# A recommendation tower on eight cores: block 0 of the pair products multiplied and transposed tile by tile, twice as many constant matmuls before it, one halving less, a later third layer, and fewer gaps between the last gathers

## The chip, the cores and the metric

The kernel runs on the 8 cores of one Trainium2 chip. Every core does the same program on its own 256 of the 2048 samples; the cores exchange nothing. The metric is the device time of the slowest core, in microseconds (us). The kernel before takes 58.33 us, the median of three runs (58.22 to 58.49).

## The reference

```
e = stack([tbl_f[ids[:, f]] for f in range(32)], axis=1)        # (2048, 32, 16)
z = sum(e[:, row, :] * e[:, col, :], axis=2)                    # all 496 pairs of fields
h = concatenate([z, dense_ctx], axis=1)                         # (2048, 496 + 16)
h = maximum(h @ W_top1 + b_top1, 0)                             # 512 wide
h = maximum(h @ W_top2 + b_top2, 0)                             # 256 wide
y = h @ W_top3                                                  # (2048, 1)
```

All is float32. Eleven tables have 1000 rows, eight 1250, and thirteen 12500 or 125000; a row has 16 numbers.

## The kernel before

**Layout.** A core's 256 samples are two tiles (t = 0 and 1) of 128 samples, one sample to a partition. The 32 fields stand in `emb` in an order of their own: places 0 to 10 and 18 to 25 hold the 19 small tables, places 11 to 17 and 26 to 31 the 13 large ones. The 496 pair products, m(m-1)/2 of them ahead of field m, are cut into four blocks of 128 features (k = 0 to 3, the last with 112 products and 16 dense inputs). A block is complete with its last field: 16, 23, 28 and 31.

**Small tables.** Their rows never come by index. TensorE (PE) spreads the low seven bits of the ids over the partitions (L399), VectorE (DVE) and ScalarE (ACT) make one-hot matrices of them, PE multiplies these with the tables in SBUF (L414), and DVE picks among the 8 or 10 candidates that this leaves, bit by bit, with a predicated copy (`choose`, L307). ACT copies the picked rows to `emb` (`place`, L568). The five rounds of small tables are handled in turn; rounds 3 and 4 belong to places 18 to 25.

**Large tables.** GpSimd (POOL) issues 26 indirect gathers, one per large table and tile (L261), gather i = 0 to 25. The first 14 are places 11 to 17, tile 0 and tile 1 in turn; the next six are places 26 to 31 of tile 0, the last six the same of tile 1. Behind each gather but the last four POOL clears 448 columns of a scratch tensor (`spacer`, L273), and only this keeps it from the next gather.

**Products.** DVE multiplies each field m with all fields ahead of it (`pairs`, L316). `PAIR_STEPS` (L212) is the order: fields 1 to 19 for both tiles in one instruction, then 20 to 23 of tile 0, 20 to 23 of tile 1, 24 to 31 of tile 0, 24 to 31 of tile 1. DVE works in order. Between field 15 and field 17 it has, in this order: bit 3 of rounds 3 and 4, bit 2 of the same, field 16 of both tiles, bit 1, bit 0 (L378 to L382). Every third step waits for the one before it (`BREAK_EVERY`).

**Features.** PE sums the 16 terms of each product while it transposes: 16 transposes accumulate in one PSUM bank (`turn`, L458), ACT copies the bank to `feat` (`keep_feat`, L575), and PE multiplies it with the first weight (`layer_1`, L467). There are eight turns: (t, k) = (0,0), (1,0), (0,1), (1,1), (0,2), (0,3), (1,2), (1,3). PE works in order too; turn i+1 stands ahead of the first layer of turn i. A turn waits for the DVE step that completes its block (`paired`). Two turns of tile 1 have their terms summed on DVE first (`VECTOR_SUMS`): (1,2) is halved by one addition (L326), so that 8 transposes are left, and (1,3) is wholly summed in three reductions (L334, L324), so that one is left.

**Constant matmuls.** `stay_warm` issues 128x512 bf16 matmuls of ones (L422), 6 at the start and `WARM_LOOKED` = 5 between the last look-up and turn (0,0). Their results are not used.

**The end.** Behind turn (1,2) PE has, in this order: layer 2 of tile 0 (16 matmuls, L473), layer 1 of (1,2) (8, L467), layer 3 of tile 0 (4, L480), turn (1,3), layer 1 of (1,3), layer 2 of tile 1, layer 3 of tile 1. ACT copies the result of tile 0 to `y` (L610), and behind it the bank of turn (1,3) to `feat`.

Of the kernel before, what the change touches and what calls it, by code (L numbers as in the profile page):

```python
# [17 lines left out]


SPACER = 448  # L20
LAST_CLOSE = 4


# [8 lines left out]

TILE_BY_TILE = (20, 24)

VECTOR_SUMS = {(1, 2): 2, (1, 3): 16}

WARM_UP = 6
WARM_LOOKED = 5


def chosen_fields(sizes, dim):
# [18 lines left out]
def build(nc, ids_rows, ids_cols, tables, small_tbl, rounds, w1, w2, dense_t, consts, out):  # L60
# [8 lines left out]
    T = B // P  # L69
    L = len(tables)  # L70
# [24 lines left out]
    def last_field(k):  # L95

        return next(m for m in range(F) if pair_row(m + 1) >= min((k + 1) * P, NPAIR))
# [14 lines left out]
    with ctx:  # L112
# [41 lines left out]
        def bank(b):  # L154
            return wide[:, b * BANK:(b + 1) * BANK]
# [53 lines left out]


        bounds = (*TILE_BY_TILE, F)
        PAIR_STEPS = [(m, 0, T) for m in range(1, bounds[0])]  # L212
        PAIR_STEPS += [(m, t, t + 1) for a, b in zip(bounds, bounds[1:]) for t in range(T) for m in range(a, b)]

        BOTH = [k for k in range(KT) if last_field(k) < bounds[-2]]
        REST = [k for k in range(KT) if k not in BOTH]
# [37 lines left out]
        @block.gpsimd  # L254
        def _(pool):

            nc.gpsimd.iota(field_gap[:, :], pattern=[[1, S]], base=0, channel_multiplier=-1).then_inc(gap_ready, 1)

            def gather(t, f):
                c = T * S + t * L + f  # L260
                nc.gpsimd.indirect_dma_start(  # L261
                    out=emb[:, t, LARGE_PLACE[f] * D:(LARGE_PLACE[f] + 1) * D], out_offset=None, in_=tables[f],
                    in_offset=bass.IndirectOffsetOnAxis(ap=cols_i[:, c:c + 1], axis=0),
                ).then_inc(gathered[t][f], 16)

            pool.wait_ge(cols_in, 16)
            order = [(t, f) for f in range(EARLY) for t in range(T)]
            order += [(t, f) for t in range(T) for f in range(EARLY, L)]
            for i, (t, f) in enumerate(order):
                gather(t, f)  # L270

                if i < T * L - LAST_CLOSE:
                    nc.gpsimd.memset(spacer[:, i * SPACER:(i + 1) * SPACER], 0.0)  # L273

        @block.vector
        def _(dve):
# [17 lines left out]
            def choose(r, bit):  # L294

                n, h = rounds[r]
                step = choice_bits(r).index(bit)
                if step == 0:
                    dve.wait_ge(cand_ready, r + 1)
                else:  # L300

                    dve.wait_ge(halved[r], step)
                a, b = D << bit, min(h, 2 << bit) * D
                nb, ns, u = banks_of[r], slots_of[r], T * FIRST[r]
                mask = bits[:, bit, u:u + nb * ns].rearrange("p (b s) -> p b s", s=ns)
                cand = candidates(r)
                nc.vector.copy_predicated(  # L307
                    cand[:, :, :, 0:b - a], mask.unsqueeze(3).to_broadcast([P, nb, ns, b - a]), cand[:, :, :, a:b]
                ).then_inc(halved[r] if bit else chosen, 1)
# [57 lines left out]
            steps = iter(PAIR_STEPS)  # L367
# [5 lines left out]
                    choose(r, bit)  # L373
                    multiply(*next(steps))

            while (step := next(steps))[0] < last_field(0):
                multiply(*step)
            for bit in choice_bits(EARLY_ROUNDS):  # L378
                for r in range(EARLY_ROUNDS, len(rounds)):
                    choose(r, bit)  # L380
                if bit == 2:
                    multiply(*step)  # L382
            for step in steps:
                multiply(*step)

# [9 lines left out]
        def _(pe):  # L395
# [66 lines left out]
            def layer_1(t, k):  # L462


                cols = slice(t * P, (t + 1) * P)
                for n in range(N1):
                    last = nc.tensor.matmul(bank(n)[:, cols], w1_sb[:, k, n * P:(n + 1) * P], feat[:, k, cols],  # L467
                                            start=(k == 0 and t == 0), stop=(k == LAST), skip_group_check=True)
                    if k == LAST:
                        last.then_inc(sums1[t], 1)  # L470
# [44 lines left out]
            for i, k in enumerate(REST[:-1]):  # L515
                if i + 1 < len(REST) - 1:
                    turn(done + i + 1)
                pe.wait_ge(feat_ready, done + i + 1)
                layer_1(1, k)
            layer_3(0, bank(4)[0:1, 2 * P:3 * P], *[(h2_by["scalar"], N2)] * N2)  # L520
            turn(done + len(REST) - 1)
            pe.wait_ge(feat_ready, done + len(REST))
            layer_1(1, LAST)

# [15 lines left out]
        @block.scalar  # L540
        def _(act):

            act.dma_start(rows_i[:, :], ids_rows).then_inc(rows_in, 16)
            nc.scalar.activation(table_load[:, :], ones[:, 0:1], ACT.Abs)
            act.wait_ge(consts_in, 16)

            def make_onehot(j):

                fs = fields_of(j)
                n, before = len(fs) * B, made(j) - 1  # L550
                act.wait_ge(ids_spread, j + 1)
                if before:

                    act.wait_ge(onehot_by["scalar"], before)
                nc.scalar.activation(distance[:, 0:n], spread_bank(j)[:, 0:n], ACT.Abs, bias=minus_row_no  # L555
                                     ).then_inc(distance_ready, 1)
                act.wait_ge(distance_ready, before + 1)
                nc.scalar.activation(onehot[:, fs[0]:fs[-1] + 1, :].rearrange("p f b -> p (f b)"), distance[:, 0:n],  # L558
                                     ACT.Relu, bias=one, scale=-1.0).then_inc(onehot_by["scalar"], 1)

            def place(r):

                n, per_tile = rounds[r][0], banks_of[r] // T
                cand = candidates(r)
                act.wait_ge(chosen, r + 1)
                for t in range(T):
                    to = emb[:, t, PLACE[r] * D:(PLACE[r] + n) * D].rearrange("p (b s d) -> p b s d", d=D, s=slots_of[r])
                    nc.scalar.copy(to, cand[:, t * per_tile:(t + 1) * per_tile, :, 0:D]).then_inc(emb_ready, 1)  # L568

            def keep_feat(i):  # L570

                t, k = TURNS[i]
                rows = LAST_PAIRS if k == LAST else P
                act.wait_ge(turned_ready, i + 1)
                nc.scalar.copy(feat[0:rows, k, t * P:(t + 1) * P], TURN_BANKS[i % len(TURN_BANKS)][0:rows, 0:P]).then_inc(feat_ready, 1)  # L575

            def layer_1_out():

                for n in range(N1):
                    act.wait_ge(sums1[0], n + 1)  # L580
                    nc.scalar.activation(h1[:, n, 0:P], bank(n)[:, 0:P], ACT.Relu, bias=b1_sb[:, n:n + 1]
                                         ).then_inc(h1_by["scalar"], 1)

            def layer_2_out():

                act.wait_ge(sums2[0], 1)
                for m in range(N2):
                    nc.scalar.activation(h2[:, m, 0:P], bank(4)[:, m * P:(m + 1) * P], ACT.Relu, bias=b2_sb[:, m:m + 1]
                                         ).then_inc(h2_by["scalar"], 1)


            place_after = {5: 0, 6: 1, 7: 2}
            for j in range(GROUPS):
                if maker(j) == "scalar":
                    make_onehot(j)
                if j in place_after:
                    place(place_after[j])
            for r in range(EARLY_ROUNDS, len(rounds)):
                place(r)

            done = T * len(BOTH) + len(REST)
            for i in range(done):
                keep_feat(i)
            layer_1_out()
            keep_feat(done)
            layer_2_out()
            for i in range(done + 1, len(TURNS) - 1):
                keep_feat(i)
            act.wait_ge(sums3, 1)
            nc.scalar.copy(y[:, 0:P], bank(4)[0:1, 2 * P:3 * P]).then_inc(y_ready, 1)  # L610
            keep_feat(len(TURNS) - 1)

            for n in range(1, N1, 2):
                act.wait_ge(sums1[1], n + 1)
                nc.scalar.activation(h1[:, n, P:2 * P], bank(n)[:, P:2 * P], ACT.Relu, bias=b1_sb[:, n:n + 1]
                                     ).then_inc(h1_by["scalar"], 1)
            act.wait_ge(sums2[1], 2)
            nc.scalar.activation(h2[:, 1, P:2 * P], bank(4)[:, 0:P], ACT.Relu, bias=b2_sb[:, 1:2]  # L618
                                 ).then_inc(h2_by["scalar"], 1)
            act.wait_ge(sums3, 2)  # L620
            nc.scalar.copy(y[:, P:2 * P], turned[0][0:1, 0:P]).then_inc(y_ready, 1)  # L621
# [65 lines left out]
```

## Time and profile before

| | |
|---|---|
| median of 3 runs | 58.33 us (58.22 to 58.49) |
| the profiled execution, its own time | 58.13 us |
| its span, first to last instruction, slowest core (core 3) | 56.0 us |
| spans of the eight cores | 55.2 to 56.0 us |
| mean granted TensorE clock of the cores | 0.908 to 0.970 |
| busy on core 3: PE, DVE, ACT, POOL | 46.2, 35.8, 17.6, 38.0 us |

The profile is of one execution. Engines are PE (matmul), PEld (its weight loads), DVE, ACT, POOL and SP. In a group of instructions "x16" is their count, and what stands in square brackets is how long the engine was idle before them and what ended that. L458 is line 458 of the kernel above. PEclk is the TensorE clock that was granted: 1.00, or 9 in a row of digits, is full, and 0.50 or 5 is half of it. Times of two consecutive matmul groups overlap by some 0.16 us, since the end of a group is the end of its pipeline; where times are added, starts are subtracted from starts.

### The profile page before, as it was taken

To read this page: it belongs to the slowest core of one execution; us is meant where nothing else is said; L and a number is where in the kernel's file an instruction comes from. 1 tells how busy PE (TensorE), PEld (TensorE's weight loads), DVE (VectorE), ACT (ScalarE), POOL (GpSimd) and SP (SyncE) were. 2 spreads that over 40 slices of the span, in tenths; PEclk is the share of its full clock that TensorE was granted. 3 is DMA by queue.
4 is the path that set the end of the run, shared out by engine and by line. 5 is a ranking of instruction groups with operands and counts; after the bars stand their busy time and mean duration, and the time that the engine had idled before them with its cause. 6 is when DMAs were issued, how large, how long until landed. Compare 5 with 4: busy or idle time off the path is not lost.

```text
span 56.0 us, 886 instructions; the slowest of 8 cores (55.2 to 56.0 us)
## 1 busy us (share of the span) xinstructions
PE 46.2 (82%) x315; PEld 39.1 (70%) x315; DVE 35.8 (64%) x77; ACT 17.6 (31%) x45; POOL 38.0 (68%) x53
## 2 busy tenths in 40 slices
PE   4956599999999992008999999999999669979960
PEld 2304387997787950008999999999999469939910
DVE  1059900279599975968199999999552999925100
ACT  1905955418969600002110101010101801434040
POOL 2029988888899888898888988888977880000000
PEclk9999955799999999965555999999999999999999
DMA  0858999999610100010010000001000000000000
GB/s 0 68 32 219 241 281 331 317 319 285 151 3 6 18 6 6 0 6 6 6 12 2 4 6 6 6 6 17 0 6 6 6 6 6 0 0 0 0 0 0
DMA packets 2955, 3.35 MB, mean 60 GB/s; under 512 B 707, under 2 KB 2056, under 8 KB 2952
## 3 DMA queue, kind: packets, MB, share of 16 engines
q1 hardware_dynamic: 2100, 3.07, 20.9%
q0 software_dynamic: 832, 0.21, 5.3%
q8 instruction: 2, 0.03, 0.2%
q10 hardware_dynamic: 20, 0.02, 0.1%
q14 instruction: 1, 0.01, 0.1%
HBM read 3.30 MB, written 0.00 MB: 59 GB/s over the span
## 4 chain that ended last, share of the span: by engine, by line
POOL 58%; PE 14%; DMA 10%; issue 7%; DVE 3%; ACT 2%; POOLq 2%
POOL emb L261 38%; POOL spacer L273 19%; PE wide L473 7%; DMA cols_i<-in_ids_cols 5%; DMA emb<-in_tbl,cols_i 5%; PE wide L467 4%; DVE prod L326 2%; PE turned L458 2%; POOLq L112 2%; DVE prod L316 1%; PE wide L480 1%; PE turned L480 1%; ACT h L618 1%; ACT feat L575 0%; ACT y L621 0%
## 5 line engine op out<-in xcount | busy, mean ns | idle before, releaser
L261 POOL DMA_INDIRECT emb<-in_tbl,cols_i x26 | 27.0, 1039 | 7.3 <-issue 4.4
L316 DVE TENSOR_TENSOR prod<-emb 128x320 f32<-128x320 f32 (+24 forms) x43 | 21.8, 541 | 6.2 <-DMA emb<-in_tbl,cols_i 4.7
L458 PE MATMUL turned<-consts_sb,prod 128*128 128x128 f32 x72 | 11.5, 329 | 5.1 <-DVE prod L316 4.0
L458 PEld LDWEIGHTS turned<-consts_sb,prod 128*128 128x128 f32 x72 | 11.0, 207 | 5.8 <-DVE prod L316 4.5
L414 PE MATMUL wide<-tbl_sb,onehot 128*128 128x128 f32 (+1 forms) x76 | 12.2, 318 | 0.7 <-DMA tbl_sb<-in_small_tbl 0.7
L414 PEld LDWEIGHTS wide<-tbl_sb,onehot 128*128 128x128 f32 x76 | 10.8, 212 | 2.1 <-issue 1.0
L273 POOL MEMSET spacer<- 128x448 f32 x22 | 10.8, 489 | 0.0
L307 DVE COPY_PREDICATED wide<-bits,wide 128x128 f32<-128x128 int32 (+7 forms) x17 | 7.1, 450 | 5.0 <-PE wide L414 4.9
L467 PE MATMUL wide<-feat,w_sb 128*128 128x128 f32 x64 | 8.4, 277 | 0.4 <-ACT feat L575 0.4
L467 PEld LDWEIGHTS wide<-feat,w_sb 128*128 128x128 f32 x64 | 7.7, 192 | 0.5 <-ACT feat L575 0.5
L575 ACT COPY feat<-turned 128x128 f32<-128x128 f32 (+1 forms) x6 | 1.6, 266 | 11.3 <-PE turned L458 11.3
L555 ACT ACTIVATE distance<-turned,consts_sb 128x512 f32<-128x512 f32 (+1 forms) x6 | 3.9, 657 | 3.5 <-DMA consts_sb<-in_consts 2.1
L558 ACT ACTIVATE onehot<-distance,consts_sb 128x512 f32<-128x512 f32 (+1 forms) x7 | 4.8, 691 | 0.2
L568 ACT COPY emb<-wide 128x64 f32<-128x64 f32 (+3 forms) x10 | 1.5, 214 | 9.6 <-DVE wide L307 9.6
L473 PE MATMUL wide<-h,w_sb 128*128 128x128 f32 x32 | 4.0, 277 | 0.0
L399 PE MATMUL turned<-rows_low,select_row 19*128 19x256 bf16 x15 | 3.0, 290 | 1.1 <-DVE rows_low L284 0.6
L458 PE MATMUL wide<-consts_sb,prod 128*128 128x128 f32 (+1 forms) x32 | 3.9, 274 | 0.0
L473 PEld LDWEIGHTS wide<-h,w_sb 128*128 128x128 f32 x32 | 3.7, 192 | 0.0
L458 PEld LDWEIGHTS wide<-consts_sb,prod 128*128 128x128 f32 (+1 forms) x32 | 3.7, 184 | 0.0
L422 PE MATMUL wide<-const-bfloat16-1.0 128*128 128x512 bf16 x6 | 2.7, 626 | 0.8 <-PEq L679 0.8
L399 PEld LDWEIGHTS turned<-rows_low,select_row 19*128 19x128 bf16 x15 | 0.9, 94 | 3.1 <-DVE rows_low L284 1.5
L575 ACT COPY feat<-wide 128x128 f32<-128x128 f32 (+1 forms) x2 | 0.5, 266 | 4.8 <-PE wide L458 4.8
(36 smaller groups left out, 20.4 us busy)
## 6 DMA issues: line engine op xcount, KB each, us to landing
w_sb<-in_w SPq DMA_DIRECT2D x1, 1024.0 KB, 10.1
tbl_sb<-in_small_tbl SPq DMA_DIRECT2D x2, 256.0 KB, 5.2
w_sb<-in_w SPq DMA_DIRECT2D x1, 512.0 KB, 10.9
tbl_sb<-in_small_tbl SPq DMA_DIRECT2D x1, 480.0 KB, 6.6
emb<-in_tbl,cols_i POOLq DMA_INDIRECT x26, 2.5
tbl_sb<-in_small_tbl SPq DMA_DIRECT2D x1, 192.0 KB, 5.8
tbl_sb<-in_small_tbl SPq DMA_DIRECT2D x1, 160.0 KB, 6.6
consts_sb<-in_consts SPq DMA_DIRECT2D x1, 69.5 KB, 3.6
```

The lines of the kernel that those rows point to most:

```text
L261: nc.gpsimd.indirect_dma_start(out=emb[:, t, LARGE_PLACE[f] * D:(LARGE_PLACE[f] + 1) * D], out_offset=None, in_=tables[f], in_offset=bass. ...
L273: nc.gpsimd.memset(spacer[:, i * SPACER:(i + 1) * SPACER], 0.0)
L307: nc.vector.copy_predicated(cand[:, :, :, 0:b - a], mask.unsqueeze(3).to_broadcast([P, nb, ns, b - a]), cand[:, :, :, a:b]).then_inc(halve ...
L316: return nc.vector.tensor_tensor(prod[:, t0:t1, r:r + m, :], a, b, ALU.mult)
L399: last = nc.tensor.matmul(spread_bank(j)[:, i * B:(i + 1) * B], select_row[:, f:f + 1].to_broadcast([S, P]), rows_low[:, :], start=True, s ...
L414: last = nc.tensor.matmul(cand[:, t * (banks_of[r] // T) + b, s, :], onehot[:, f, t * P:(t + 1) * P], tbl_sb[:, OFF[f]:OFF[f] + WIDTH[f]], ...
L422: nc.tensor.matmul(into[:, :], ones[:, 0:P], ones, start=True, stop=True)
L458: last = nc.tensor.matmul(into[0:rows, 0:P], src[:, d, :] if terms > 1 else summed[:, :], ident, is_transpose=True, start=(d == 0), stop=( ...
L467: last = nc.tensor.matmul(bank(n)[:, cols], w1_sb[:, k, n * P:(n + 1) * P], feat[:, k, cols], start=(k == 0 and t == 0), stop=(k == LAST), ...
L473: return nc.tensor.matmul(into, w2_sb[:, k, m * P:(m + 1) * P], h1[:, k, t * P:(t + 1) * P], start=(k == 0), stop=(k == N1 - 1))
L555: nc.scalar.activation(distance[:, 0:n], spread_bank(j)[:, 0:n], ACT.Abs, bias=minus_row_no).then_inc(distance_ready, 1)
L558: nc.scalar.activation(onehot[:, fs[0]:fs[-1] + 1, :].rearrange("p f b -> p (f b)"), distance[:, 0:n], ACT.Relu, bias=one, scale=-1.0).the ...
```

## The change

Five edits. (1) `PAIR_STEPS` splits field 16, the last of block 0, into a step for tile 0 and one for tile 1; the first stands behind the bit-3 choices, the second behind the bit-2 choices. (2) `WARM_LOOKED` goes from 5 to 10. (3) Turn (1,2) is no longer halved on DVE: its 16 transposes all run on PE. (4) PE issues turn (1,3) ahead of layer 3 of tile 0, and ACT copies that turn's bank ahead of tile 0's result. (5) The spacer behind gathers 14, 16, 18 and 20 goes.

```diff
-VECTOR_SUMS = {(1, 2): 2, (1, 3): 16}
+VECTOR_SUMS = {(1, 3): 16}
-WARM_LOOKED = 5
+WARM_LOOKED = 10
+SPACED_ALL = 14

-        PAIR_STEPS = [(m, 0, T) for m in range(1, bounds[0])]
+        FIRST_TURNED = last_field(0)
+        PAIR_STEPS = [(m, 0, T) for m in range(1, FIRST_TURNED)]
+        PAIR_STEPS += [(FIRST_TURNED, t, t + 1) for t in range(T)]
+        PAIR_STEPS += [(m, 0, T) for m in range(FIRST_TURNED + 1, bounds[0])]

                 gather(t, f)
-                if i < T * L - LAST_CLOSE:
+                if i < SPACED_ALL or (i % 2 and i < T * L - LAST_CLOSE):
                     nc.gpsimd.memset(spacer[:, i * SPACER:(i + 1) * SPACER], 0.0)

-            while (step := next(steps))[0] < last_field(0):
+            while (step := next(steps))[0] < FIRST_TURNED:
                 multiply(*step)
             for bit in choice_bits(EARLY_ROUNDS):
                 for r in range(EARLY_ROUNDS, len(rounds)):
                     choose(r, bit)
+                if bit == 3:
+                    multiply(*step)
                 if bit == 2:
-                    multiply(*step)
+                    multiply(*next(steps))

+            turn(done + len(REST) - 1)
             layer_3(0, bank(4)[0:1, 2 * P:3 * P], *[(h2_by["scalar"], N2)] * N2)
-            turn(done + len(REST) - 1)

-            for i in range(done + 1, len(TURNS) - 1):
+            for i in range(done + 1, len(TURNS)):
                 keep_feat(i)
             act.wait_ge(sums3, 1)
             nc.scalar.copy(y[:, 0:P], bank(4)[0:1, 2 * P:3 * P]).then_inc(y_ready, 1)
-            keep_feat(len(TURNS) - 1)
```

## Rows read from the trace of the kernel before

**Rows 1.** The page: granted clock in 40 slices, the chain by engine, gather landing.
```profile
PEclk9999955799999999965555999999999999999999
...
POOL 58%; PE 14%; DMA 10%; issue 7%; DVE 3%; ACT 2%; POOLq 2%
...
emb<-in_tbl,cols_i POOLq DMA_INDIRECT x26, 2.5
```

**Rows 2.** Timeline of PE, core 3: start, duration (us), line, operation, operands.
```profile
20.07 1.25 PE L422 MATMUL turned<-const-bfloat16-1.0 128*128 128x512 bf16 x5
25.37 6.42 PE L458 MATMUL turned<-consts_sb,prod 128*128 128x128 f32 x32 [4.05 <-DVE prod L316]
...
32.52 1.97 PE L458 MATMUL wide<-consts_sb,prod 128*128 128x128 f32 x16
34.33 1.06 PE L467 MATMUL wide<-feat,w_sb 128*128 128x128 f32 x8
...
42.35 1.95 PE L467 MATMUL wide<-feat,w_sb 128*128 128x128 f32 x16
45.36 1.14 PE L458 MATMUL turned<-consts_sb,prod 128*128 128x128 f32 x8 [1.05 <-DVE prod L326]
46.33 1.95 PE L473 MATMUL wide<-h,w_sb 128*128 128x128 f32 x16
48.12 1.06 PE L467 MATMUL wide<-feat,w_sb 128*128 128x128 f32 x8
49.11 0.60 PE L480 MATMUL wide<-h,consts_sb 128*1 128x128 f32 x4
49.64 0.32 PE L458 MATMUL turned<-consts_sb,summed 128*112 128x128 f32 x1
50.31 1.16 PE L467 MATMUL wide<-feat,w_sb 128*128 128x128 f32 x8 [0.35 <-ACT feat L575]
```

**Rows 3.** Timeline of DVE, core 3.
```profile
21.66 0.66 DVE L316 TENSOR_TENSOR prod<-emb 128x480 f32<-128x480 f32 x1 [1.04 <-DMA emb<-in_tbl,cols_i]
22.24 1.95 DVE L307 COPY_PREDICATED wide<-bits,wide 128x384 f32<-128x384 int32 x4
24.62 0.69 DVE L316 TENSOR_TENSOR prod<-emb 128x512 f32<-128x512 f32 x1 [0.43 <-issue]
27.85 12.07 DVE L316 TENSOR_TENSOR prod<-emb 128x544 f32<-128x544 f32 x21 [1.47 <-DMA emb<-in_tbl,cols_i]
43.29 0.66 DVE L316 TENSOR_TENSOR prod<-emb 128x448 f32<-128x448 f32 x1 [1.08 <-DMA emb<-in_tbl,cols_i]
48.67 0.67 DVE L324 TENSOR_REDUCE summed<-prod 128x31 f32<-128x496 f32 x1
```

**Rows 4.** The same in narrow windows: first choices (bit 3), fields 22 and 23.
```profile
22.24 0.75 DVE L307 COPY_PREDICATED wide<-bits,wide 128x384 f32<-128x384 int32 x2
...
31.07 0.98 DVE L316 TENSOR_TENSOR prod<-emb 128x352 f32<-128x352 f32 x2
```

**Rows 5.** Timeline of PE, first two turns on cores 4, 5 and 6.
```profile
25.60 6.57 PE L458 MATMUL turned<-consts_sb,prod 128*128 128x128 f32 x32 [3.46 <-DVE prod L316]
...
25.42 5.48 PE L458 MATMUL turned<-consts_sb,prod 128*128 128x128 f32 x32 [2.44 <-DVE prod L316]
...
25.49 5.07 PE L458 MATMUL turned<-consts_sb,prod 128*128 128x128 f32 x32 [3.49 <-DVE prod L316]
```

**Rows 6.** Windows of PE, core 5: stretch, its length, PE busy (instructions), granted clock.
```profile
27.00:29.00 2.00, 2.00 (x12) 0.50 0.12 12
```

**Rows 7.** Timeline of POOL, core 3: gather 10, its spacer, gather 11, unspaced gather 23.
```profile
20.37 1.08 POOL L261 DMA_INDIRECT emb<-in_tbl,cols_i  x1 [0.17 <-issue]
21.45 0.49 POOL L273 MEMSET spacer<- 128x448 f32 x1
22.10 1.05 POOL L261 DMA_INDIRECT emb<-in_tbl,cols_i  x1 [0.16 <-issue]
...
42.08 0.95 POOL L261 DMA_INDIRECT emb<-in_tbl,cols_i  x1 [0.27 <-issue]
```

## Prediction, before the result was known

> **What bounds the kernel now.** I read the spans of the cores first: the slowest is core 3 with 56.0 us, in an execution of 58.13 us, so 2.13 us lie outside the span. The chain of waits comes next [rows 1]: 58% of it is POOL. The gathers follow one another without a pause, and the last ones decide when tile 1 can be finished. The timelines of PE and DVE show how the chain leaves POOL [rows 2, 3]. DVE has waited 1.08 us when gather 22 lets field 28 of tile 1 start at 43.29; this product and its halving let turn (1,2) start at 45.36, before which PE had been idle for 1.05 us. From there PE is the chain: 8 transposes, layer 2 of tile 0, layer 1, layer 3, turn (1,3), the copy on ACT, layer 1 at 50.31, and so on to the end.
>
> The second thing to see is that this 1.05 us is all the spare time PE has. From 25.37 to 44.3 it is never idle on core 3. Before 25.37 it was idle for 4.05 us, and the granted clock is down in the slices around there [rows 1]: the two turns that follow need 6.42 us for 32 transposes, where 16 at the full clock take 1.81 from start to start (34.33 - 32.52), so that 32 should take 2 x 1.81 + 0.16 = 3.78 [rows 2]. It is so on other cores: after 3.46, 2.44 and 3.49 us of idle, cores 4, 5 and 6 need 6.57, 5.48 and 5.07 [rows 5]. The half clock outlasts the idle time: core 5 is at 0.50 from 27 to 29, when PE has been at work again since 25.42 [rows 5, 6]. Losses on the four cores: 2.6, 2.8, 1.7, 1.3 us. Today they hurt little, because the next turn, (0,1), can't start before DVE has done field 23 of tile 0, at 31.07 + 0.98 = 32.05 [rows 4], and on core 3 PE comes to it at 32.52.
>
> **Field 16 by tile.** Field 16 now awaits gather 11, the one of tile 1, issued at 22.10, and starts at 24.62; gather 10, the one of tile 0, was issued at 20.37 [rows 7], and with the page's 2.5 to landing [rows 1] it is there at 22.9. With the bit-3 choices over at 22.24 + 0.75 = 22.99 [rows 4], field 16 of tile 0 runs from 23.05. Its price isn't in the trace: between 0.35 (half of 0.69 for both tiles [rows 3]) and 0.49 (half of 0.98, two one-tile steps that are wider [rows 4]); I take 0.4, from the nearer row, so 23.45. The bit-2 choices (1.95 - 0.75 = 1.2) end at 24.65, and field 16 of tile 1 at 25.05. The first turn thus starts at about 23.5 and not 25.37: 1.9 us earlier. The extra DVE instruction (0.1 at most beyond halving the work) is hidden, since field 17 waits for gather 13 until 27.85 in any case [rows 3]. That is the point that matters: **nothing from field 17 on comes earlier on DVE**, and turn (0,1) still waits until 32.1.
>
> **Ten constant matmuls.** Five take 1.25 [rows 2], so the five more end at 22.57 and not 21.32, before the first turn's 23.5: hidden, and PE's idle time there shrinks from 4.05 to about 1 us. On core 5, where the idle time is 2.44, they would end about when its products are ready, so at worst some tenths are added that the next gap absorbs.
>
> **The gap that this makes.** With the clock held, turn (0,0) takes 23.5 to 25.3, turn (1,0) to 27.1, layer 1 of (0,0) 0.9, to 28.0 or 28.2 with its pipeline. Then PE has nothing until 32.1: 3.9 us idle on core 3, and by the same shift (1.9 earlier, 1.3 to 2.8 quicker) 3.4 or more on the others. The idle time that the first two edits took from before the turns stands behind them, as long as it was. All four gaps of 2.44 to 4.05 that I list were followed by half clock. Now the half clock would fall on turns (0,1), (1,1) and (0,2), and behind those PE has no pause.
>
> **The rest of PE's work, at the full clock.** Turn (0,1) at 32.12 instead of 32.52. From its start to that of the last double layer 1 are 42.35 - 32.52 = 9.83, that double layer is 16 matmuls for 1.79 (48.12 - 46.33, same count and shape), so PE reaches turn (1,2) at 43.74 [rows 2]. **No halving**: DVE loses 1.2 us, and the turn has 16 transposes, 1.81 instead of 0.97 (46.33 - 45.36). Is the product there? Each spacer dropped replaces 0.49 + 0.16 by 0.27 before the next gather [rows 7]: 0.38 each, four of them 1.5. If the closer gathers stretch instead, it is 0; I take 1.5, since 0.95 for an unspaced gather is the row that shows one. Gather 22 then lands at 41.8 and field 28 is done at 42.4, 1.3 before PE comes. With nothing gained it would be 43.95, 0.2 late. DVE's last reduction moves from 49.34 by 1.2 and at least part of the second 0.9 to about 47.3, and turn (1,3) starts at 43.74 + 1.81 + 1.79 + 0.99 = 48.33; also covered, and without any gain on POOL it would be some 0.4 late.
>
> **Layer 3 later.** Turn (1,3) no longer waits behind 0.53 of layer 3 (49.64 - 49.11), which now fills the time until its bank is copied: 0.67 from turn to layer 1 (50.31 - 49.64), against 0.15 + 0.53. Layer 1 of (1,3) starts at 49.0 instead of 50.31 [rows 2]. The result of tile 0 is copied later on ACT, but before layer 2 of tile 1 asks for it. All behind 50.31 moves as one.
>
> So without any loss of clock: -1.62 (turn (1,2) earlier) + 0.84 (16 transposes) - 0.53 = **-1.3 us**, 56.8 against 58.13. PE bounds it, from 32.1 to the end.
>
> **The loss of clock.** At half clock PE does about half the work, and every microsecond lost behind 32.1 is on the path. The rows give its size: 1.3 to 2.8 us on the cores listed, two of the four above 2.5 [rows 2, 5]. The slowest core sets the time, so I take 2.7: 58.13 - 1.3 + 2.7 = **59.5 us**. The profiled execution was 0.2 below the median, which would make it 59.7; against that, the core with the worst clock needn't be the one with the longest span, and spans differ by 0.8 (55.2 to 56.0). I stay at 59.5. At the least every core loses 1.3: 58.1, 58.3 as a median. At most the low stretch of core 3 in the page, 5 slices of 1.4 us, falls wholly on work, half of 7 is 3.5: 60.3.
>
> The Trainium skill (TensorE: Matmul & The Clock Gate, in the section HAM oscillation) gives the penalty as the time at the low clock times one minus 1.2/2.4, half of it. By the rows core 3 loses 2.6 in the 5.6 us from 25.37 to the end of its low slices, a little under half; by the page's rule it would be 2.8, and the sum 0.2 higher.
>
> **Rivals.** *The clock holds or falls harmlessly.* Then PE is 1.3 us earlier, 56.8, as a median 57.0. For it: the gap follows 4.7 us of dense work, and the constant matmuls are more. Against it: before today's gaps stood dense work too, and a 2.44 us idle was enough. It decides as soon as no core shows 0.50 between 30 and 40 us. *Only a short fall.* All eight cores have the mildest case, 1.3 to 1.7: 58.3 to 58.7 as a median. Against it: two of the four rows have the long one, and one core in eight is enough. *The first turns don't come earlier.* If gather 10 or 9 lands late (its landings are known only as a median of 2.5 [rows 1]), the gap stays where it is and clock is lost where it costs little: about 57.3. It would have to happen on all cores. *The close gathers stretch.* Gathers 14 to 25 gain nothing; alone that costs 0.2 to 0.4 of the 1.3 (57.1 to 57.4), and beside a lost clock nothing.
>
> **Chances.** Forecast 0.60; clock holds 0.12; short fall 0.16, of which 0.09 within half a per cent and 0.07 above; first turns not earlier 0.05; gathers stretch with the clock held 0.04, of which 0.01 within; something worse than 60.3 0.03. Half a per cent, 58.04 to 58.62, is about what a measurement here can tell from no change. Faster 0.12 + 0.05 + 0.03 = 0.20, same 0.09 + 0.01 = 0.10, slower 0.60 + 0.07 + 0.03 = 0.70. The range takes in the short fall at its lower end and the long stretch at its upper: 58.2 to 60.3; left out are the faster cases, 0.20, and the worst.
>
> **What would show it.** Constant matmuls x10 ending near 22.5; the first transposes near 23.5 with under 1.5 us idle before them and 16 in about 1.8; then 3.4 to 4 us idle before turn (0,1) at 32.1, released by DVE L316; PEclk 5 in slices between 31 and 39 us; no idle time on PE before turn (1,2), and POOL gone from most of the chain. I am wrong if PEclk stays 9 there, if PE waits for DVE or a gather before turn (1,2), or if that gap is under 2.4 us.

## The result and the profile after

The changed kernel takes **60.02 us** (median of four runs, 59.74 to 60.24) against 58.27 us of the kernel before on the same chip; the ratio is **1.030, 95% interval 1.027 to 1.033**. It is slower, as forecast, and 60.02 lies in the range (58.2 to 60.3), half a microsecond above the 59.5. The number came out so near by two losses of which the prediction had only one, so its nearness is in part luck. An execution in which one die is over 1% longer than the other at a lower clock, or which is over 1.5% above the fastest of its kernel, is called slow; it counts in the medians and ranges given here and not in the ratios.

The spans of the cores, first to last instruction, with their mean granted clock, from the profile of the changed kernel:

```profile
core 0: 56.2 us, clock 0.970
core 1: 58.2 us, clock 0.971
core 2: 57.6 us, clock 0.941
core 3: 57.8 us, clock 0.970
core 4: 56.0 us, clock 0.970
core 5: 55.6 us, clock 0.939
```

Before, the cores lay within 0.8 us; now they lie 2.6 us apart, and cores 1 and 3 have the same clock as core 0. Something other than the clock separates them, and it is no accident of this execution: in all four, core 1 or core 3 is the slowest (57.9 to 58.4). The page of core 1, granted clock by slices and the chain by engine, answers to [rows 1]:

```profile
PEclk9999999999999999999999965799999999999999
...
PE 32%; POOL 23%; DVE 15%; DMA 9%; issue 8%; another core or an unknown queue 7%; ACT 2%; DVEq 0%
```

The half clock has moved from 24 to 31 us to three slices (33 to 38 us). POOL fell from 58% of the chain to 23%. And 7% of the chain, 4 us, has a releaser that the profile can't name.

Timeline of PE on core 1 of the changed kernel (line numbers are up to 7 higher than before: L465 is `turn`, L474 `layer_1`, L429 the constant matmuls), answering to [rows 2]:

```profile
21.47 2.35 PE L429 MATMUL turned<-const-bfloat16-1.0 128*128 128x512 bf16 x10
23.66 3.85 PE L465 MATMUL turned<-consts_sb,prod 128*128 128x128 f32 x32
27.35 1.06 PE L474 MATMUL wide<-feat,w_sb 128*128 128x128 f32 x8
32.49 2.61 PE L465 MATMUL wide<-consts_sb,prod 128*128 128x128 f32 x16 [4.09 <-DVE prod L320]
34.90 1.92 PE L474 MATMUL wide<-feat,w_sb 128*128 128x128 f32 x8
36.61 2.23 PE L465 MATMUL turned<-consts_sb,prod 128*128 128x128 f32 x16
...
39.57 1.96 PE L465 MATMUL turned<-consts_sb,prod 128*128 128x128 f32 x16
...
42.27 1.91 PE L465 MATMUL wide<-consts_sb,prod 128*112 128x128 f32 x16
44.01 1.06 PE L474 MATMUL wide<-feat,w_sb 128*128 128x128 f32 x8
46.24 1.16 PE L474 MATMUL wide<-feat,w_sb 128*128 128x128 f32 x8 [1.17 <-ACT feat L582]
47.23 1.96 PE L465 MATMUL turned<-consts_sb,prod 128*128 128x128 f32 x16
...
51.71 0.27 PE L465 MATMUL turned<-consts_sb,summed 128*112 128x128 f32 x1
51.91 0.60 PE L487 MATMUL wide<-h,consts_sb 128*1 128x128 f32 x4
52.44 1.16 PE L474 MATMUL wide<-feat,w_sb 128*128 128x128 f32 x8
```

The first two turns start at 23.66 and take 3.85 for 32 transposes, at the full clock. Then PE is idle for 4.09 us, until DVE has done field 23 of tile 0 (L320 is `pairs`). Turns (0,1) and (1,1) run slowly: from the start of (0,1) to that of (0,2) are 39.57 - 32.49 = 7.08 us, where the kernel before, at the full clock, has 37.91 - 32.52 = 5.39 on core 3. The loss is 1.69 us.

The unforeseen part is the 1.17 us at 46.24. PE waits there for ScalarE's copy of turn (0,3), whose last transpose by PE's own records ends at 42.27 + 1.91 = 44.18. ScalarE, same core, around it:

```profile
41.57 0.27 ACT L582 COPY feat<-turned 128x128 f32<-128x128 f32 x1 [2.43 <-PE turned L465]
45.92 0.27 ACT L582 COPY feat<-wide 112x128 f32<-112x128 f32 x1 [4.08 <-remote]
46.76 1.14 ACT L588 ACTIVATE h<-wide,consts_sb 128x128 f32<-128x128 f32 x4 [0.58 <-PE wide L474]
```

The copy starts at 45.92, 1.74 after those records; every other copy of this core from turn (1,0) on starts 0.04 or 0.05 after them. I call this a **late copy**. Core 3 has one of 1.98 us at the same turn (and 0.72 at the turn before), core 2 one of 0.77, cores 4 to 7 and core 0 none (0.05 at most). From the start of turn (0,3) to that of (1,2) core 1 needs 47.23 - 42.27 = 4.96 us and core 0 45.35 - 41.82 = 3.53. That is 1.43 of the 2.0 us between their spans; another 0.44 is the later start of turn (0,1) (32.49 against 32.05). In the kernel before, ScalarE's copies on core 3 are all 0.04 behind; on cores 4, 5 and 7 the one of turn (1,2) is 0.33, 0.38 and 0.15 behind.

### The profile page after: what moved, and what is told of

Its sections match the earlier page's. It is cut to its first block, busy times and chain, and to the rows that moved or that the text cites. A ratio compares the mean times of both kernels' runs of the same rounds, so it can differ in the third digit from the quotient of the medians.

```text
span 58.2 us, 908 instructions; the slowest of 8 cores (55.6 to 58.2 us)
## 1 busy us (share of the span) xinstructions
PE 49.5 (85%) x328; PEld 41.6 (72%) x328; DVE 34.7 (60%) x77; ACT 17.5 (30%) x45; POOL 36.6 (63%) x49
## 4 chain that ended last, share of the span: by engine, by line
PE 32%; POOL 23%; DVE 15%; DMA 9%; issue 8%; another core or an unknown queue 7%; ACT 2%; DVEq 0%
POOL emb L265 15%; DVE prod L320 10%; PE turned L465 10%; PE wide L474 10%; POOL spacer L277 8%; PE wide L480 6%; DMA cols_i<-in_ids_cols 5%; DVE wide L311 5%; PE wide L465 4%; DMA emb<-in_tbl,cols_i 4%; ACT feat L582 1%; PE wide L487 1%; PE turned L487 1%; ACT h L624 1%
## 5 line engine op out<-in xcount | busy, mean ns | idle before, releaser
L320 DVE TENSOR_TENSOR prod<-emb 128x256 f32<-128x256 f32 (+23 forms) x44 | 21.7, 532 | 4.7 <-DMA emb<-in_tbl,cols_i 3.6
L421 PE MATMUL wide<-tbl_sb,onehot 128*128 128x128 f32 (+1 forms) x76 | 13.8, 348 | 0.0
L421 PEld LDWEIGHTS wide<-tbl_sb,onehot 128*128 128x128 f32 x76 | 12.4, 242 | 1.6 <-issue 1.5
L474 PE MATMUL wide<-feat,w_sb 128*128 128x128 f32 x64 | 9.5, 297 | 1.2 <-ACT feat L582 1.2
L465 PE MATMUL turned<-consts_sb,prod 128*128 128x128 f32 x80 | 10.0, 282 | 0.0
L465 PEld LDWEIGHTS turned<-consts_sb,prod 128*128 128x128 f32 x80 | 9.7, 196 | 0.3 <-DVE prod L320 0.3
L474 PEld LDWEIGHTS wide<-feat,w_sb 128*128 128x128 f32 x64 | 8.6, 210 | 1.6 <-ACT feat L582 1.6
L277 POOL MEMSET spacer<- 128x448 f32 x18 | 8.8, 488 | 0.0
L465 PE MATMUL wide<-consts_sb,prod 128*128 128x128 f32 (+1 forms) x32 | 4.5, 302 | 4.1 <-DVE prod L320 4.1
L465 PEld LDWEIGHTS wide<-consts_sb,prod 128*128 128x128 f32 (+1 forms) x32 | 4.1, 189 | 4.2 <-issue 4.2
L406 PE MATMUL turned<-rows_low,select_row 19*128 19x256 bf16 x15 | 3.7, 346 | 0.7 <-DVE rows_low L288 0.7
L395 DVE TENSOR_SCALAR h<-wide,consts_sb 128x128 f32<-128x128 f32 x2 | 0.7, 351 | 5.1 <-PE wide L474 5.0
L429 PE MATMUL wide<-const-bfloat16-1.0 128*128 128x512 bf16 x6 | 2.7, 626 | 0.8 <-PEq L685 0.8
```

The source lines that it names most:

```text
L320: return nc.vector.tensor_tensor(prod[:, t0:t1, r:r + m, :], a, b, ALU.mult)
L406: last = nc.tensor.matmul(spread_bank(j)[:, i * B:(i + 1) * B], select_row[:, f:f + 1].to_broadcast([S, P]), rows_low[:, :], start=True, s ...
L421: last = nc.tensor.matmul(cand[:, t * (banks_of[r] // T) + b, s, :], onehot[:, f, t * P:(t + 1) * P], tbl_sb[:, OFF[f]:OFF[f] + WIDTH[f]], ...
L429: nc.tensor.matmul(into[:, :], ones[:, 0:P], ones, start=True, stop=True)
L465: last = nc.tensor.matmul(into[0:rows, 0:P], src[:, d, :] if terms > 1 else summed[:, :], ident, is_transpose=True, start=(d == 0), stop=( ...
```

## The experiments

e1 to e4 ran on one chip, e5 to e8 on a second, e9 to e11 on a third and e12 on a fourth, each beside runs of the kernel before on the same chip; a ratio is always against those. e2, e5 and e11 have no ratio. Each profile is of one execution.

**e1: the four spacers back.**

```diff
-                if i < SPACED_ALL or (i % 2 and i < T * L - LAST_CLOSE):
+                if i < T * L - LAST_CLOSE:
```

> The changed kernel, with the spacer put back behind gathers 14, 16, 18 and 20; the other four edits stay. In the changed kernel cores 1, 2 and 3 showed a second loss beside the clock: ScalarE copied the bank of turn (0,3) 1.7, 0.8 and 1.9 us after PE's last transpose of it, and PE stood still for it for up to 1.4 us. Theory A (the denser gathers do that): the late copy is gone, cores 1 and 3 come down by 1.4 to 1.9 us to the 56.3 of the others, and the time is 58.4 to 58.8. Theory B (it comes with the longer PE program or with something else of the other edits): the late copy stays, the time stays at 59.8 to 60.2. The clock theory alone: gathers are off the path, no change but for the late copy.

Measured: 59.37 us (58.81 to 60.51), ratio 1.021 (1.018 to 1.024), against 1.030 (1.027 to 1.033): the denser gathers cost about 0.5 us. Late copies are down to 0.27 on core 1 and 0.08 on core 3. ScalarE is still late behind them: the relus of layer 1 of tile 0 (L588), whose last ends 0.5 us after PE's last matmul of it on cores 4 to 7, end 1.93 us after it on core 1 and 1.26 to 1.44 after it on cores 0, 2 and 3. PE stands idle for only 0.18 us by it. Theory A, though the time stays higher than it said, because one core or another loses more clock. The spans:

```profile
core 1: 56.5 us, clock 0.970
core 2: 55.5 us, clock 0.938
core 3: 56.6 us, clock 0.970
core 4: 56.7 us, clock 0.940
core 5: 56.3 us, clock 0.970
core 6: 54.3 us, clock 1.000
```

Core 6 is an experiment within the experiment: it had 3.50 us of idle time too, and its clock didn't fall. Timeline of PE on core 6 of e1:

```profile
31.44 2.04 PE L465 MATMUL wide<-consts_sb,prod 128*128 128x128 f32 x16 [3.50 <-DVE prod L320]
...
34.21 1.96 PE L465 MATMUL turned<-consts_sb,prod 128*128 128x128 f32 x16
...
36.90 1.96 PE L465 MATMUL turned<-consts_sb,prod 128*128 128x128 f32 x16
```

From turn (0,1) to turn (0,2) are 36.90 - 31.44 = 5.46 us, and the core is done at 54.3, 1.2 to 2.4 us ahead of the others.

**e2: only field 16 by tile and the ten constant matmuls**, on the kernel before.

> The kernel before with field 16 by tile and ten constant matmuls, nothing else of the change. Clock theory: PE idle about 3.9 us before turn (0,1) at 32.1, PEclk at half for 3.4 to 6.8 us behind it, turns from there 1.7 to 2.7 us late. PE had 1.05 us to spare before turn (1,2), and 0.4 by an earlier turn (0,1), so 0.3 to 1.3 us are left: 58.6 to 59.6 us. Rival (the split and the constant matmuls cost nothing and the loss is in the other three edits): 58.2 to 58.4.

Measured: 59.3 us (59.05 to 60.39), the kernel before 58.19 on the same chip. The two edits meant for the first block are about 1 us slower by themselves (0.9 by the two shortest executions, 1.1 by the medians), inside what the clock theory gave. In its profile six cores have a low clock starting between 30.5 and 33.1 us. Two have none there: cores 4 and 5, after 3.44 and 2.42 us idle, with 55.2 and 55.4 us. The slowest, core 6 (57.0), lost clock only. But core 1 has a late copy too, of 1.05 us at turn (0,3), although here only the last four gathers have no spacer.

**e3: only the other three edits.**

> The kernel before with the other three edits: no halving, turn (1,3) ahead of layer 3 of tile 0, four spacers fewer; field 16 and the five constant matmuls as before. By the sum of the prediction PE comes to turn (1,2) at 43.7 to 44.3 and the end is 0.8 to 1.3 us earlier: 57.0 to 57.5 us. If the denser gathers make the late copy of turn (0,3) (theory A), up to 1.9 us come back on some cores: 58.3 to 59.2.

Measured: 57.88 us (57.12 to 59.29), ratio 0.990 (0.987 to 0.994). Faster, but by 0.6 us and not by 1.3. In its profile six cores end at 54.2 to 54.9, core 3 at 55.5 and core 1 at 55.8 with a late copy of 1.14 us; core 1 is the slowest in nine of the eleven executions. Both theories have a part.

**e4: the idle time before turn (0,1) filled.**

```diff
             for i in range(both + 1):
+                if i == 2:
+                    stay_warm(15, turned[0])
                 turn(i)
```

> The changed kernel with 15 more constant matmuls (128x512 bf16, about 3.2 us, results not used) between layer 1 of (0,0) and turn (0,1), where PE is idle. Clock theory: PEclk stays at 1.00 through turns (0,1), (1,1), (0,2); the 1.7 to 2.6 us come back on every core; 58.2 us if the late copy of turn (0,3) on cores 1 and 3 stays, 56.9 if it goes with the clock. Rival (the loss isn't the clock but something else in these turns): no change from 60.0.

Measured: 58.3 us (57.99 to 60.62), ratio 1.001 (0.998 to 1.004), against 1.030: filling the gap gives 1.7 us back. No core is at half clock between 14 and 54 us. From turn (0,1) to turn (0,2) core 1 needs 37.37 - 31.90 = 5.47 us again:

```profile
31.90 2.05 PE L465 MATMUL wide<-consts_sb,prod 128*128 128x128 f32 x16
...
37.37 1.96 PE L465 MATMUL turned<-consts_sb,prod 128*128 128x128 f32 x16
```

The spans show what is left:

```profile
core 0: 54.8 us, clock 0.969
core 1: 56.2 us, clock 1.000
...
core 6: 54.0 us, clock 1.000
core 7: 54.7 us, clock 1.000
```

Core 1 had the full clock throughout and is 1.4 us behind core 0; it is the slowest core in all ten executions. ScalarE on core 1 of e4:

```profile
40.05 0.27 ACT L584 COPY feat<-turned 128x128 f32<-128x128 f32 x1 [3.11 <-PE turned L465]
43.99 0.27 ACT L584 COPY feat<-wide 112x128 f32<-112x128 f32 x1 [3.67 <-remote]
```

The copies are 0.72 and 2.02 late. So the two losses are separate: one goes with the clock, the other stays at full clock.

**e5: e4 with the samples rotated by four cores.**

> e4 with the samples of the eight cores rotated by four: core 1 works on what core 5 had, core 5 on what core 1 had. In e4 the clock held, and only core 1 (56.0 to 56.6) and less so core 3 stood out from cores at 54 to 55, with ScalarE's copy of turn (0,3) 2.0 us behind PE's records on core 1. If the data do it (ids, values), core 5 is the late one now, and core 7 the second; if the place does, core 1 and core 3 stay late. The time stays at 58.0 to 58.5 either way.

Measured: 59.09 us (57.88 to 63.11), four runs that scatter too much for a ratio. The profile answers the question: late copies on core 3 (1.20), 1 (0.34) and 2 (0.16), none on cores 4 to 7. It isn't the ids or the values of a core. It was another chip than e4's.

**e6: e4 with the four spacers back.**

> e4 with the spacer back behind gathers 14, 16, 18 and 20. Theory A (the denser gathers make the late copy, as e1 against the changed kernel hints, 59.3 against 60.0): core 1 comes down from 56.2 to 55.3 or less, 57.2 to 57.6 us. Theory B (dense PE work on all cores makes it, whatever the gathers): 58.0 to 58.4, as e4. The tail without the clock's loss is bound by PE, so the 1.5 us by which the gathers come later cost 0 to 0.4.

Measured: 57.82 us (57.27 to 58.14), **ratio 0.985 (0.981 to 0.989)**. The lowest ratio of all, though e8's below is not apart from it: 0.9 us below the kernel before and 3.6% (2.1 us) below e1, which differs by the 15 filling matmuls only, each ratio taken beside the kernel before on its own chip. Late copies are 0.25, 0.55, 0.37 and 0.56 on cores 0 to 3, and at turn (1,2), when the last four gathers, which have no spacers, have been issued. The relus ahead of it are later still. PE ends layer 1 of tile 0 on core 1 at 42.32 + 1.95 = 44.27, the last relu ends at 46.73, 2.46 later (0.5 on cores 4 to 7), and PE waits for it 0.72 us:

```profile
42.32 1.95 PE L474 MATMUL wide<-feat,w_sb 128*128 128x128 f32 x16
45.85 0.88 ACT L590 ACTIVATE h<-wide,consts_sb 128x128 f32<-128x128 f32 x3 [1.11 <-remote]
46.79 2.05 PE L480 MATMUL wide<-h,w_sb 128*128 128x128 f32 x16 [0.72 <-ACT h L590]
```

**e7: e4 with a spacer behind every gather.**

```diff
-                if i < SPACED_ALL or (i % 2 and i < T * L - LAST_CLOSE):
+                if i < T * L:
```

> e4 with a spacer behind every gather, the last four too. Theory A: no late copy on any core; but gathers 23 to 25 are issued 0.4, 0.8 and 1.1 us later still, so the last reduction comes about 1 us after PE wants it: 57.8 to 58.6. Theory B: the late copy of 1 to 2 us on core 1 stays, and hides that: 58.2 to 58.8.

Measured: 57.97 us (57.9 to 58.42), ratio 0.995 (0.990 to 1.000). Not one late copy on any core: from turn (1,0) on all are 0.04. And no late relu: on core 1 of e7 the last ends at 44.57, 0.51 after PE's 44.06, and the other cores differ from it by 0.01.

```profile
42.11 1.95 PE L474 MATMUL wide<-feat,w_sb 128*128 128x128 f32 x16
43.43 1.14 ACT L590 ACTIVATE h<-wide,consts_sb 128x128 f32<-128x128 f32 x4 [0.85 <-PE wide L474]
```

The spans are 55.1 to 55.8. What is gained there is lost again: PE stands idle for up to 0.53 us before turn (1,3), which needs DVE's last reduction.

**e8: no halving and the later layer 3 alone**, spacers, field 16 and five constant matmuls as before.

> The kernel before with two of the five edits: no halving, turn (1,3) ahead of layer 3 of tile 0; all spacers kept. By the sum, PE bounds up to turn (1,2) and DVE's last reduction comes 0.4 us after PE is ready for turn (1,3): 57.2 to 57.6. Against e3 (the same with four spacers fewer, 57.9, core 1 at 56): theory A gives core 1 no longer late and 57.2 to 57.5; theory B gives the same 57.9 as e3.

Measured: 57.72 us (57.52 to 58.5), ratio 0.989 (0.986 to 0.993), the same as e3 within the intervals. With four spacers fewer (e3) there is no more to be had. In its profile cores 0, 1 and 3 have late copies of 0.57, 0.69 and 0.87 us at turn (1,2), and on core 3 (56.3, the slowest) PE waits 1.02 us for a late relu. And e6, which has beyond e8 the split of field 16, the ten constant matmuls and the filling, gets 0.985 against 0.989: with the clock repaired the earlier first turns bring nothing that these intervals show.

**e9: e4 with a spacer behind all but the last two gathers.**

> e4 (the changed kernel with the idle time before turn (0,1) filled) with a spacer behind every gather but the last two. Close-gather theory, from e6 (last four close: late copies of 0.2 to 0.6 us on cores 0 to 3) and e7 (none close: no late copy, but 0.45 us of waiting for DVE's last reduction): two close gathers make little or no late copy and take about half of that wait: 57.4 to 57.8 us. Rival (late copies depend on PE's density alone): core 1 or 3 is 1 us above the others again, 58.0 and more.

Measured: 58.45 us (57.97 to 59.43), ratio 1.003 (1.000 to 1.006). The expectation on the time missed. The profile has no late copy, and its spans (54.4 to 55.5) are no longer than those of e7; but 2.3 to 3.3 us lie outside the span, where e7 has 2.1 to 2.5 and the kernel before 2.1. I can't say where that time goes.

**e10: the kernel before with the four spacers gone and nothing else.**

> The kernel before with the four spacers gone and nothing else. Without late copies, gather 22 comes 1.5 us earlier and the 1.05 us for which PE waits before turn (1,2) goes, so 57.2 to 57.5 us. Close-gather theory: copies come late by up to 2 us on cores 1 and 3 around 40 to 46 us, and use up that gain on these cores: 57.9 to 58.5.

Measured: 58.81 us (58.61 to 61.41), ratio 1.011 (1.004 to 1.017). Slower, by about 1%. Cores 4 to 7 end at 54.2 to 55.0, earlier than before, as the first theory has it; core 3 ends at 56.8, with copies 1.17 and 1.91 late. It is the slowest core in all four executions.

**e11: e4 with no spacer from gather 14 on.**

```diff
-                if i < SPACED_ALL or (i % 2 and i < T * L - LAST_CLOSE):
+                if i < SPACED_ALL:
```

> e4 with no spacer at all behind gather 14 and later, the densest of the series. Close-gather theory: the late copies start earlier than turn (0,3) or grow, on cores 0 to 3 only: 58.3 to 60. Rival (only the amount of PE work counts): as e4, 58.3, with a late copy at turn (0,3) only.

Measured: 64.44 us (63.56 to 65.82). PE has the same work as in e4. Spans of the cores of e11:

```profile
core 0: 57.0 us, clock 0.970
core 1: 60.3 us, clock 0.972
core 2: 56.6 us, clock 1.000
core 3: 61.9 us, clock 0.945
core 4: 54.5 us, clock 1.000
core 5: 55.1 us, clock 1.000
core 6: 53.8 us, clock 1.000
core 7: 54.6 us, clock 1.000
```

ScalarE on core 3 of e11, where turn (1,1) ended at 36.81 by PE's records:

```profile
34.16 0.27 ACT L584 COPY feat<-wide 128x128 f32<-128x128 f32 x1 [6.64 <-PE wide L465]
43.55 0.27 ACT L584 COPY feat<-turned 128x128 f32<-128x128 f32 x1 [9.12 <-remote]
45.22 0.27 ACT L584 COPY feat<-turned 128x128 f32<-128x128 f32 x1 [1.41 <-remote]
```

and on core 5, with the same gathers as close:

```profile
39.96 0.27 ACT L584 COPY feat<-turned 128x128 f32<-128x128 f32 x1 [2.43 <-PE turned L465]
42.60 0.27 ACT L584 COPY feat<-wide 112x128 f32<-112x128 f32 x1 [2.37 <-PE wide L465]
```

The copies of core 3 are 6.7 and 5.7 us late, those of cores 4 to 7 0.04 or 0.05. PE is idle for 4.36 us until 43.87 by it, and behind that the granted clock of core 3 is 0.50 from 43.9 to 48 us: a part of e11's time is again clock.

The gathers themselves are the same on both dies. The twelve from gather 14 on are issued within 14.70 us on core 3 and 14.67 on core 5, and their data are not late: DVE starts its reduction of 816 columns (L338) at 42.23 on core 3 and at 42.07 on core 5. Late is what ScalarE waits for from PE.

With the PE work held, what PE loses by waiting for ScalarE on the worst core grows, if unevenly, with the number of gathers without a spacer: nothing in e7 and e9 (none and two of them), 0.72 us in e6 (four), 0.62 in e5 and 1.44 in e4 (eight), 4.36 at once in e11 (twelve). The longest late copy goes the same way: none, 0.6, 1.2 and 2.0, 6.7. That taking out spacers makes ScalarE late is shown, on one chip by e5, e6 and e7 and on another by e9 and e11. Not shown is whether it is the shorter distance or the missing clearing itself, what else sets the size (e2 has a late copy of 1.05 and e8 one of 0.87 with only the last four close), and why one die has them and not the other.

**e12: e6 with half a spacer behind gathers 22 to 24**.

> e6 (the changed kernel with the idle time before turn (0,1) filled and the four spacers back, 0.985 of the time before) with half a spacer (224 columns, about 0.25 us) behind each of gathers 22 to 24. Close-gather theory: the gathers come 1.4 us apart and not 1.2, between e6 (late copies of 0.2 to 0.6 us on cores 0 to 3) and e7 (none): late copies under 0.2 us, the last reduction 0.1 to 0.4 us later than in e6, 57.2 to 57.6 us, or 0.98 to 0.99 of before. Rival (late copies have nothing to do with the distance of the gathers): as e6, with 0.5 us on cores 1 and 3.

Measured: 58.13 us (57.55 to 59.07), ratio 0.998 (0.994 to 1.001). It missed: at turn (1,2) late copies of 0.37 to 0.78 are there, with the last gathers issued 1.4 us apart, this time on cores 4 to 7, and none on cores 0 to 3. So half a spacer isn't enough, the die that has them isn't always the first, and their size doesn't simply follow the distance. As the chips differ, e6's 0.985 against this 0.998 isn't the effect of the half spacers alone.

## Why the prediction was right and where it was not

*Field 16 by tile, constant matmuls.* Right. The one-tile product took 0.42 us on core 1 (0.4 taken), ten constant matmuls 2.35 (2.5), both hidden; the first turn started at 23.66 (23.5).

*The gap.* Right: turn (0,1) at 32.49 on core 1, 32.05 on core 0 (32.1), after 3.1 to 4.1 us idle on the eight cores (3.9 on core 3, 3.4 or more on the others, were worked out), released by DVE. The low clock fell where it was said. e2 shows the two edits as slower by themselves, and e4 and e6 that filling the gap takes it back.

*The loss of clock.* The mechanism holds; the term was too large for this execution. From turn (0,1) to turn (0,2), 7.07 or 7.08 us on cores 0, 1, 3, 4 and 7, 6.80 and 6.79 on cores 5 and 6 and 7.97 on core 2, against 5.39: 1.7, 1.4 and 2.6 us. The forecast had the long case (2.7) for the slowest core; only core 2 had it here, and it wasn't the slowest. Over several executions e6 against e1 puts the clock at 2.1 us and e4 against the changed kernel at 1.7. The length of the idle time alone doesn't decide it: core 6 of e1 kept the clock after 3.50 us and core 4 of e2 after 3.44, while core 5 of the kernel before lost it after 2.44.

By the Trainium skill (TensorE: Matmul & The Clock Gate, section HAM oscillation) the loss is half the time spent at the low clock. The low stretch of core 1 of the changed kernel, the three slices of 1.45 us with digits 6, 5 and 7, gives (0.4 + 0.5 + 0.3) x 1.45 = 1.7 us, an estimate, as a digit is good to a tenth only; 1.69 was lost: here the trace agrees.

*The gathers.* **This step failed.** "The close gathers stretch ... beside a lost clock nothing" considered only when gathers land. They did come earlier, gather 22 at 39.34 on core 3 instead of 40.71, 1.4 us (1.5 was taken). But with them what PE releases comes late: late copies of 1.7 and 2.0 us on cores 1 and 3, of which 1.17 and 1.40 us stood as idle time on PE. That is most of what put cores 1 and 3 at 58.2 and 57.8, above core 0 with the same clock at 56.2. The condition "PE waits for DVE or a gather before turn (1,2)" wasn't met, but the promise of no idle time on PE there was broken, by a cause that was on no list. The price is 0.5 us of the time by e1, 0.6 by e10 and 0.9 by e4 against e6; only e3 against e8 shows none. Clock and gathers together cost 2.6 us, whether the spacers are put back first (0.5, then 2.1 by e6 against e1) or the gap is filled first (1.7 by e4, then 0.9), each good to some 0.3 us. And the rest of the change gained 0.9 (e6) where 1.3 was summed: 58.27 - 0.9 + 2.6 = 60.0. The forecast had 2.7 for the clock alone where 2.6 for the clock and the gathers belonged. A term that was too large hid one that was missing, and that is luck.

*The rest of PE's work and layer 3.* Right, and best seen where both losses are absent. Core 6 of e1 ended at 54.3 and the cores of e6 without late copies at 54.3 to 55.0, where 56.0 - 1.3 = 54.7 was worked out. Turn (1,2) started at 45.35 on core 0, which is 43.74 + 1.6. From turn (1,3) to its layer 1 are 52.44 - 51.71 = 0.73 us (0.67), layer 3 standing between, and DVE's last reduction, over at 47.98 on core 1, was never waited for. The kernel gains 0.9 us by it in e6 (of 1.3 summed), 0.6 in e8.

*Rivals.* The short fall of 1.3 to 1.7 us was the case of seven cores, but not of all, and alone it would have given 58.3 to 58.7. The other three didn't take place. "The clock holds" is e4 and e6, made by hand: 58.3 and 57.8, not 57.0. In e4 the late copies are most of the difference. In e6 the lateness of ScalarE is only a part: core 1, where PE waits 0.72 us for it, ends at 56.0, but cores without any end at up to 55.0 and not at 54.7, and 2.1 to 2.8 us lie outside the span, where 2.13 was taken.

## What to carry to other kernels

An idle time on TensorE that is taken away at one place and stands at the next gains nothing, and can cost: before, the half clock fell on turns behind which PE had 0.5 to 1.4 us to spare on the eight cores, after, on turns behind which it had none. Ask what the next wait is fixed by (here gather 13 and seven products) before an earlier start is paid for. Filling the wait just ahead of dense work with constant matmuls was worth 1.7 to 2.1 us, but it only gave back what the earlier start had lost: e6 is not clearly faster than e8, which never made that start. A gap between gathers that looks like lost time can be what keeps PE's releases of ScalarE on time: compare the start of what another engine does with its producer's end on every core, not on the slowest alone, and all that it does, not one kind (here relus as well as copies).

## What the runs showed of the hardware

- Where indirect gathers were issued 1.2 to 1.6 us apart without a spacer, instead of 1.6 to 1.8 with one, ScalarE started up to 6.7 us after the end of the transposes in PE's records (core 3 of e11), and 2.0 us after it on a core with the granted clock at 1.00 (core 1 of e4). The profile calls the releaser remote. Whether the transposes really end late, or only their semaphore does, is open.
- Late copies of 0.2 us and more befell only cores 0 to 3 in ten kernels on several chips, data rotated or not, and only cores 4 to 7 in e12 and in the kernel before (0.33 and 0.38). What differs between the dies wasn't tried.
- The granted clock fell to 0.50 after 2.44 us of idle time on PE (core 5 of the kernel before) and after every longer one of that profile, and stayed at 1.00 after 2.42 (core 5 of e2), 3.44 (core 4 of e2) and 3.50 (core 6 of e1). It can fall after the idle time is over: on core 7 of e2 it does at about 33.1 us, when PE has been at work since 32.01.
- The time outside the span went from 1.8 us (e3, e10) to 3.3 (e9), and from 1.8 to 2.7 between executions of one kernel (e12); its cause stays open.
